# Causal attention: the output projection as three fp32r products, ACT rounding the values and DVE taking the remainders

## The edit

ACT now rounds each chunk of `out_bank` to fp32r (`attnT` high), and DVE subtracts that from the bank into the remainder (`attnT` low); the bank comes free after the subtraction. `w_u` is loaded later, into the space of the query weights once those are split, and is itself split into high and low parts by ACT and DVE behind their first units, ahead of the loop; PE waits for the low part where it waited for the load. The projection is high x high, high x low and low x high, 48 matmuls a pair. In ACT's program the rounding of the last chunk stands ahead of `before(UNITS)`, which empties ring slot 12.

```diff
--- before.py
+++ after.py
@@ -192,6 +192,7 @@
         self.probT_ready = s.counting("probT_ready", UNITS)
         self.weighted = s.counting("weighted", UNITS)
 
+        self.out_high = s.counting("out_high", self.chunks)
         self.out_ready = s.counting("out_ready", self.chunks + 1)
         self.projected = s.sem("projected")
         self.bias_added = s.counting("bias_added", 1)
@@ -266,10 +267,16 @@
                                  self.probT[:, u % 2, j * P:(j + 1) * P], start=True, stop=True)
         last.then_inc(self.weighted.sem, 1)
 
-    def copy_out(self, copy, eng, i, c):
-
-        eng.wait_ge(self.weighted.sem, self.weighted.at(i, (c + 1) * self.chunk_units))
-        copy(self.attnT(c), self.out_bank[:, :]).then_inc(self.out_ready.sem, 1)
+    def round_out(self, act, i, c):
+
+        act.wait_ge(self.weighted.sem, self.weighted.at(i, (c + 1) * self.chunk_units))
+        act.copy(self.attnT(c)[0], self.out_bank[:, :]).then_inc(self.out_high.sem, 1)
+
+    def out_remainder(self, dve, i, c):
+
+        high, low = self.attnT(c)
+        dve.wait_ge(self.out_high.sem, self.out_high.at(i, c + 1))
+        dve.tensor_tensor(low, self.out_bank[:, :], high, ALU.subtract).then_inc(self.out_ready.sem, 1)
 
     def pe_first(self, pe, qT, kT):
 
@@ -303,7 +310,7 @@
         for b in range(2):
             pairs = terms(b)
             for n, (a, w) in enumerate(pairs):
-                last = pe.matmul(self.out_bank[:, b * D:(b + 1) * D], a, w, start=(n == 0), stop=(n == len(pairs) - 1))
+                last = split_product(pe, self.out_bank[:, b * D:(b + 1) * D], a, w, n == 0, n == len(pairs) - 1)
         last.then_inc(self.projected, 1)
 
     def dve_residual(self, dve, i, x):
@@ -326,7 +333,10 @@
                 self.act_exp(act, i + 1, u + 2 - UNITS)
             if u not in self.vector_copies:
                 self.copy_probT(act, i, u, act.copy)
+            if u >= 1 and u % self.chunk_units == 0:
+                self.round_out(act, i, u // self.chunk_units - 1)
             after(u)
+        self.round_out(act, i, self.chunks - 1)
 
     def dve_first(self, dve):
         self.dve_max(dve, 0, 0)
@@ -349,9 +359,9 @@
             if u in self.vector_copies:
                 self.copy_probT(dve, i, u, dve.tensor_copy)
             if u >= 1 and u % self.chunk_units == 0:
-                self.copy_out(dve.tensor_copy, dve, i, u // self.chunk_units - 1)
+                self.out_remainder(dve, i, u // self.chunk_units - 1)
             after(u)
-        self.copy_out(dve.tensor_copy, dve, i, self.chunks - 1)
+        self.out_remainder(dve, i, self.chunks - 1)
         if exists(i + 1):
             self.links.end()
 
@@ -369,17 +379,19 @@
         s = Scope(nc, ctx, "a0")
         w_nat = s.sb("w_nat", [P, 3, KD, HW])
         w = [s.sb(f"w_{part}", [P, 3, KD, HW], F32R) for part in ("high", "low")]
-        wu = s.sb("wu", [P, MT, D])
+        wu_nat = w_nat[:, 0, :, :].rearrange("p k (t d) -> p (k t) d", d=D)
+        wu = [s.sb(f"wu_{part}", [P, MT, D], F32R) for part in ("high", "low")]
         bu = s.sb("bu", [P, D])
         xnT = [s.sb(f"xnT_{part}", [P, KD, 2 * P], F32R) for part in ("high", "low")]
         qT = [s.sb(f"qT{n}", [P, MT, 2 * P]) for n in range(2)]
         kT = [s.sb(f"kT{n}", [P, MT, 2 * P]) for n in range(2)]
         v = [s.sb(f"v{n}", [P, 2, HW]) for n in range(2)]
-        attnT = s.sb("attnT", [P, 2, MT, P])
+        attnT = [s.sb(f"attnT_{part}", [P, 2, MT, P], F32R) for part in ("high", "low")]
         ln = LayerNorm(s, x)
         ring = Ring(s, SLOTS)
         att = CausalAttention(s, ident, (ident_bf, mask_bf),
-                              lambda c: attnT[:, c // 2, 4 * (c % 2):4 * (c % 2) + 4, :].rearrange("p t q -> p (t q)"),
+                              lambda c: [part[:, c // 2, 4 * (c % 2):4 * (c % 2) + 4, :].rearrange("p t q -> p (t q)")
+                                         for part in attnT],
                               vector_copies=(0, 2, 4, 6))
         w_loaded = [s.sem(f"w_loaded{m}") for m in range(3)]
         out_loaded = s.sem("out_loaded")
@@ -396,7 +408,8 @@
             sp.dma_start(x[:, 0:4, :], x_tiles[:, 0:4, :]).then_inc(x_loaded, 16)
             for m, src in enumerate((w_q, w_k, w_v)):
                 sp.dma_start(w_nat[:, m, :, :], src.rearrange("(k p) n -> p k n", p=P)).then_inc(w_loaded[m], 16)
-            sp.dma_start(wu[:, :, :], w_u.rearrange("(k p) n -> p k n", p=P)).then_inc(out_loaded, 16)
+            sp.wait_ge(low_ready, 1)
+            sp.dma_start(wu_nat[:, :, :], w_u.rearrange("(k p) n -> p k n", p=P)).then_inc(out_loaded, 16)
             sp.dma_start(bu[:, :], on_all_partitions(b_u)).then_inc(out_loaded, 16)
             sp.wait_ge(x_loaded, 16)
             sp.dma_start(x[:, 4:NB, :], x_tiles[:, 4:NB, :]).then_inc(x_loaded, 16)
@@ -452,7 +465,7 @@
                 return v[par][:, b, h * HD:(h + 1) * HD]
 
             att.pe_first(pe, qT, kT)
-            pe.wait_ge(out_loaded, 32)
+            pe.wait_ge(low_ready, 4)
             for i, par in pairs_by_two(pe):
                 def before(u):
                     if u == 1:
@@ -472,7 +485,8 @@
                 att.on_pe(pe, i, par, qT, kT, head_values, before, after)
                 produce(i + 2, 0)
                 produce(i + 2, 1)
-                att.pe_project(pe, i, lambda b: [(attnT[:, b, t, :], wu[:, t, :]) for t in range(MT)])
+                att.pe_project(pe, i, lambda b: [([part[:, b, t, :] for part in attnT], [part[:, t, :] for part in wu])
+                                                 for t in range(MT)])
 
         def empty(eng, n, r, par, scaled_copy):
 
@@ -524,6 +538,8 @@
                     weight_high(2)
             empty(act, 1, 0, 1, scaled_copy)
             att.act_first(act)
+            act.wait_ge(out_loaded, 32)
+            act.copy(wu[0][:, :, :], wu_nat[:, :, :]).then_inc(high_ready, 1)
             for i, par in pairs_by_two(act):
                 def before(u):
                     if u - 1 in AFTER:
@@ -560,6 +576,8 @@
             empty(dve, 1, 1, 1, scaled_copy)
             dve.wait_ge(x_loaded, 32)
             att.dve_first(dve)
+            dve.wait_ge(high_ready, 4)
+            dve.tensor_tensor(wu[1][:, :, :], wu_nat[:, :, :], wu[0][:, :, :], ALU.subtract).then_inc(low_ready, 1)
             for i, par in pairs_by_two(dve):
                 def before(u):
                     if u - 1 in AFTER:
```

## The program it belongs to

```python
x = x + _L0_attn_ref(_layernorm(x, axis=-1), w_q, w_k, w_v, w_u, b_u)
...
q, k, v = x @ w_q, x @ w_k, x @ w_v        # heads of 64, q and k scaled
dot = jnp.where(causal, jnp.einsum('bqhd,bkhd->bhqk', q, k), -inf)
out = jnp.einsum('bhqk,bkhd->bqhd', jax.nn.softmax(dot, axis=-1), v).reshape(bs, n, h * hd)
return out @ w_u + b_u
...
```

## The kernel as it stood

| what | value |
|---|---|
| median of three runs | 2093.97 us |
| the profiled execution, and its span | 2091.08 us, 2089.4 us |
| PE, DVE, ACT busy over the span | 90%, 63%, 32% |
| PE busy in 100 to 150 us and 150 to 200 us (causal attention) | 49.54 and 49.38 of 50 us each, granted clock 1.00 |
| DVE copy of `out_bank` to `attnT`, 128x512 (L272) | 32 times, mean 681 ns |
| ACT copy of the same shape out of PSUM (L255) | 32 times, mean 596 ns |
| split of one weight of 128x2048: ACT cast (L516), DVE subtraction (L543) | mean 1897 ns, mean 2285 ns |

### Its profile

One profiled execution on the slowest core, in us unless ns is written; L12 is line 12 of the kernel. 1 busy time (PEld: TensorE's weight loads), 2 busy tenths in 40 slices (PEclk: granted clock), 3 DMA queues, 4 the chain that ended last, 5 costly groups with the idle time before them and its releaser, 6 DMA issues. The chain is left out here.

```text
span 2089.4 us, 43354 instructions
## 1 busy us (share of the span) xinstructions
PE 1887.6 (90%) x16947; PEld 1562.4 (75%) x16947; DVE 1317.8 (63%) x3525; ACT 658.2 (32%) x1491; POOL 159.5 (8%) x118
## 2 busy tenths in 40 slices
PE   6999998799459999999999858869899999999998
PEld 5877886576348887887788735557788888888887
DVE  4555555377558888888888546655655555555554
ACT  3444344244122312321231124525323232332332
POOL 0000000110100000000000054631000000000000
PEclk9999999799559999999999879989999999999999
DMA  4000000000730000000000030001100010000001
GB/s 153 1 0 0 0 1 1 11 16 10 149 63 2 1 1 0 1 1 1 0 1 1 2 99 1 0 1 36 31 16 31 15 30 15 26 19 16 30 15 41
DMA packets 43212, 43.73 MB, mean 21 GB/s; under 512 B 3906, under 2 KB 42338, under 8 KB 43106
## 3 DMA queue, kind: packets, MB, share of 16 engines
q1 hardware_dynamic: 43106, 42.44, 7.7%
HBM read 40.34 MB, written 2.10 MB: 20 GB/s over the span
## 5 line engine op out<-in xcount | busy, mean ns | idle before, releaser
L2208 PE MATMUL f_out<-f_ko,f_gel 128*128 128x256 f32 x1024 | 238.3, 393 | 15.5 <-DVE f_gel L2377 14.7
L2208 PEld LDWEIGHTS f_out<-f_ko,f_gel 128*128 128x128 f32 x1024 | 198.8, 197 | 45.6 <-DVE f_gel L2377 14.2
L2645 DVE TENSOR_TENSOR m_act_up<-m_silu,m_up 128x512 f32<-128x512 f32 x136 | 93.6, 688 | 212.9 <-PE m_up L586 207.0
L2572 ACT ACTIVATE m_silu<-m_gate 128x512 f32<-128x512 f32 x136 | 81.4, 598 | 270.7 <-PE m_gate L586 270.7
L2631 DVE SCALAR_TENSOR_TENSOR g_x<-m_y,m_combine,g_x 128x256 f32<-128x256 f32 x272 | 118.9, 479 | 51.7 <-PE m_y L586 50.2
L232 ACT ACTIVATE a_prob<-a_score,a_neg_max 128x128 f32<-128x128 f32 x256 | 90.5, 365 | 170.2 <-DVE a_neg_max L222 170.2
L586 PE MATMUL f_act<-f_hT_pair_high,f_kiT_high 128*128 128x256 f32 x384 | 123.4, 321 | 0.3 <-ACT f_gel L2253 0.3
L2253 ACT ACTIVATE f_gel<-f_act 128x512 f32<-128x512 f32 x128 | 75.4, 597 | 126.0 <-PE f_act L586 107.5
L586 PE MATMUL f_act<-f_hT_pair_low,f_kiT_high 128*128 128x256 f32 x384 | 108.1, 282 | 0.0
L586 PE MATMUL f_act<-f_hT_pair_high,f_kiT_low 128*128 128x256 f32 x384 | 107.9, 281 | 0.0
L2637 DVE TENSOR_TENSOR m_hidden_low<-m_act_up,m_hidden_high 128x512 fp32r<-128x512 f32 x136 | 93.3, 686 | 1.5
(11 more groups left out here) (373 smaller groups left out, 4878.2 us busy)
## 6 DMA issues: line engine op xcount, KB each, us to landing
f_gel<-in_L_ffn_key_in SPq DMA_DIRECT2D x2, 2048.0 KB, 21.6
f_ko<-in_L_ffn_key_out SPq DMA_DIRECT2D x2, 2048.0 KB, 33.5
g_experts_w<-in_L_ffn_w_gate SPq DMA_DIRECT2D x16, 256.0 KB, 2.7
g_experts_w<-in_L_ffn_w_up SPq DMA_DIRECT2D x16, 256.0 KB, 3.0
g_experts_w<-in_L_ffn_w_down SPq DMA_DIRECT2D x16, 256.0 KB, 3.6
m_chunked_ctx<-in_ctx SPq DMA_DIRECT2D x8, 256.0 KB, 2.7
fp_wq_nat<-in_L_ffn_w_q SPq DMA_DIRECT2D x1, 2048.0 KB, 10.3
g_ctx_next<-in_ctx SPq DMA_DIRECT2D x8, 256.0 KB, 2.7
```

Of the source, the lines that this page charges most:

```text
L2208: last = pe.matmul(out_bank[:, t, :], gel[:, r, t * P:(t + 1) * P], ko[:, r, :], start=(r == 0), stop=(r == R - 1))
L2572: act.activation(silu[:, m, :], gate_bank[m][:, :], ACT.Silu).then_inc(silu_ready[m].sem, 1)
L2645: dve.tensor_tensor(act_up[:, m, :], silu[:, m, :], up_bank[m][:, :], ALU.mult) \
```

## Forecast, written ahead of the run

PE was taken to bound the stage, busy over 98% of it at full clock. Release 23 us plus opening 5.7 less saving 9 gave 20 us more, 2114 us, range 2105 to 2121, with chance 0.90 of slower.

## Measured

The kernel now needs 0.76% more time.

The changed kernel takes 2111.52 us in the median of four runs (2105.28 to 2115.64), the kernel before 2094.30; the ratio is 1.0076, with a 95% interval of 1.0061 to 1.0092. That is 17.2 us slower.

The account below looks back on a forecast made before the run.

Parts of the forecast that it names:

- The saving: Projection on PE: 48 fp32r products need about 5.9 us instead of 7.1, some 1.2 us less a pair, 9 us in all.
- The release of the single output bank: In each pair, ACT's rounding, then DVE's step delay PE: 3 us a pair, somewhat less in the last two, 23 us.
- The way out that was allowed for: ACT and DVE run far enough ahead that PE's other work hides longer releases: 2091 us; no separate chance given.
- The bank's freeing: At the seventh unit's values and the chunk before, the output bank is free 0.9 us later; the first chunk's is hidden.
- the pair's end: ACT waits for the last chunk before emptying a ring slot, so two transposes and the projection come about 1.2 us later.
- The opening: Before PE's loop, once: ACT's 1.90 and DVE's 2.29 us run first, loop starts at 47.7 instead of 42.0, 5.7 us.

## Looking back

### Why the prediction was right, and where its terms were off

The kernel became 17.2 us slower (2094.30 to 2111.52 us) where 20 us were forecast: the time lies in the range of 2105 to 2121, and the direction is the one forecast. Two of the three terms missed their size, in opposite directions.

- **The saving** (nine us forecast): PE's output projection went from 7.01 to 5.84 us a pair, because 48 fp32r products of 256 columns follow each other at 0.12 us. With the two costs below taken away, the attention stage ended 9.59 us earlier than in the original kernel. This term was right. The Trainium skill, page "FP8 and Floating Point Precision", section "TensorE Precision Notes", has true fp32 as four passes over the array; three products in place of four passes would by that be an estimated 0.75 of the time, and the trace has 0.83 (5.84 of 7.01).

- **The release of the single output bank** (23 us forecast, 3.0 a pair): this is the main cause of the slowdown. ACT's rounding (0.60 us) and DVE's subtraction (0.69 us) stand one behind the other where one DVE copy (0.68 us) stood, and PE comes later for it at three places in a pair. With the release put back into one step, and all matmuls kept, the stage ended 18.5 us earlier, about 1 us of it because the loop began earlier in that execution (17.9 with the opening mended as well), which is 2.2 to 2.3 us a pair. The way out that was allowed for, that PE's other work hides the longer release and the kernel takes 2091 us, held at the first chunk alone; at the next two PE sat idle for 0.6 to 0.7 us. The mechanism was right and the size too large. The bank's freeing was counted 0.9 us later at each of two places, while PE came later by 0.77 and 0.69 us: from the rounding's start to PE's restart it took the 1.38 us that were counted (125.92 to 127.30), but ACT began to round 0.12 us ahead of the listed end of the exponentials (126.04), where the forecast had started it. And the pair's end was put at 1.2 us for 0.88.

- **The reason given for the pair's end** did not hold: it was said that ACT's rounding in front of a ring slot's emptying holds the transposes and the projection back by 1.2 us. The transposes did come 1.3 us later (1.92 us behind the last values, 0.59 before), and the list of waits names that slot. But the projection behind them came only 0.88 later, and with the slot emptied first, PE waited for the remainder instead, and a pair became only 0.2 us shorter. Two waits ran side by side there (for the slot and for the remainder), and taking away the one that ended last uncovered the other.

- **The opening** (5.7 us forecast): ACT and DVE split the output weights (1.94 and 2.29 us) while PE, all ahead of it done, waited. The wait came as forecast, the loop began 6.1 us later. What the prediction left out is the clock: PE stood idle for 7.15 us, its granted clock fell from 2.4 to 1.2 GHz, and the first production of the loop ran at half speed, 2.7 us longer. So the term was too small by 3 us. With the split moved into idle time of the two engines the stage ended 9.1 us earlier, at a granted clock of 1.00 throughout. The Trainium skill, page "TensorE: Matmul & The Clock Gate", section "HAM oscillation — how this bites in real kernels", takes the penalty of a throttled stretch as half its length; from PE's restart at 48.13 to the rise at about 54.4 that gives an estimate of 3.1 us, near the 2.7 read off the rows.

As measured the terms are 18.2 us for the release and 8.8 for the opening (each the mean of its two differences) and 9.6 saved. That they give the 17.4 us by which the stage ended later follows from how they are taken. The evidence is that each cost came out nearly the same with and without the other (18.5 and 17.9 us, 9.1 and 8.5), and that the rows of the changed kernel alone give the opening as 6.1 and 2.7 us and the saving as eight times 1.17. That the forecast of 20 came so near was in part luck: a term too large by 5 us and a term too small by 3 us partly cancelled.

### What to carry to other kernels

When a buffer is released by one copy and the consumer already waits for that copy, a second step behind it can be paid in full, each time: here a step of 0.69 us cost 0.69 to 0.88 us at three places of a pair, and at the one place where PE had other work no wait showed. Compare the added step with the saving per use, not the busy times of the engines that do it (ACT was 32% busy here). One-time work in front of a loop belongs where its engines sit idle anyway: the same two instructions cost about 9 us at the loop's door and nothing that showed when they ran 10 to 13 us earlier. Before blaming the wait that ended last, look for the one that would have ended just before it.

### What the runs showed that was not expected

One wait of 7.15 us in front of the loop cost PE's clock as well: half rate from 44.2 us, while PE still waited, until 54.4 us, with 0.21 us between products instead of 0.12.

Most of the spread of the total shows behind this stage. Behind the last addition to x all these kernels run the same code, and it took 1719.3 us in the profiled execution before (2089.4 less 370.1), 1715.8 with the change, 1728.8 with the weights split earlier, 1723.5 with the release in one step and 1716.6 with both. PE's granted clock goes with it: by the clock records of these traces PE stood at 1.2 GHz for 204, 184, 224, 210 and 187 us of that rest, which puts the five in the same order. From the shortest to the longest (1715.8 and 1728.8 us) PE's busy time for the same 14291 instructions grew from 1539 to 1554 us, so its work ran slower; it did not wait more. The runs of the kernel before show the same: the one of 2088.17 us has a mean granted clock of 0.952, the one of 2102.61 us 0.944. With such a spread in the rest, medians of a few runs can differ from a stage's gain by some us, as they did with the weights split earlier (12.4 us above the kernel before, its stage 8.3 us later) and with both edits (5.3 us below it, its stage 9.6 us earlier). What sends one execution to the lower clock for longer than another was not settled.
